# Gate and up as seven block products, and a fixed bound for the scale of h

## The diff under test

Gate and up become block products: `W` and `x` are cut into 2 x 2 blocks, from which four sums each are formed, and seven products of a half by a half replace eight. A unit is one half of the gate and up columns for 1024 tokens; one token tile of 128 from each half of a batch makes the two block columns, so that a product is 2 x 3 matmuls of 128x128 by 128x512. The loops are unrolled: 32 units, each with seven pairs of products (gate, up) and then four down tiles of the step before. VectorE adds the products, ScalarE takes the silu, GpSimd multiplies h and forms the low halves. The sums of the weights and their low halves are formed on GpSimd, and the maximum of a matrix goes over DRAM to all partitions. `h` is scaled by a fixed bound (`H_BOUND`) and no maximum of it is taken.

```diff
+            for q in range(2, UNITS):
+                s, i = q // 2 - 1, q % 2
+                products1(q)
+                products6(q)
+                products2(q)
+                products7(q)
+                products5(q)
+                products4(q)
+                products3(q)
+                for t in range(i * 4, i * 4 + 4):
+                    down(s, t)
+            for t in range(8):
+                down(STEPS - 1, t)
```

TensorE's waits, and one product:

```diff
+            def product(q, w, p, ps, fresh, done):
...
+                for k in range(2):
+                    a, b = wfh[e % 2][w][:, form_w, k, rows], wfl[e % 2][w][:, form_w, k, rows]
+                    nc.tensor.matmul(ps[:], a, xh[:, form_x, k, tok], start=(fresh and k == 0), stop=False,
+                                     skip_group_check=True)
+                    nc.tensor.matmul(ps[:], a, xl[:, form_x, k, tok], start=False, stop=False, skip_group_check=True)
+                    last = nc.tensor.matmul(ps[:], b, xh[:, form_x, k, tok], start=False, stop=(k == 1),
+                                            skip_group_check=True)
+                last.then_inc(done[p], 1)
...
+            def products5(q):
+                pe.wait_ge(silu11, q + 1)
+                product(q, 0, "p5", ps_g[q % 2], True, g_mm)
+                pe.wait_ge(h11_ready, q + 1)
+                product(q, 1, "p5", ps_u[q % 2], True, u_mm)
```

ScalarE's order in a unit, and what it does for the weights (`weights_in(q)` gives a gate matrix in the third unit of an expert, an up matrix in the fourth, and a down matrix in the first):

```diff
+            def w_in_place(n):
+                act.wait_ge(w_scaled, n + 1)
+                nc.scalar.activation(raw[:], raw[:], ACT.Copy, scale=scale[:, n:n + 1]).then_inc(raw_scaled, 1)
...
+            def w_high_sums(n):
+                e, w = n // 3, n % 3
+                act.wait_ge(w_summed, (e * 2 + w) * 4 + 4)
+                nc.scalar.copy(wfh[e % 2][w][:, WS1:WS4 + 1], sums_view(e % 2, w)).then_inc(wh_sums, 1)
...
+            for q in range(2, UNITS):
+                first_products(q)
+                n = weights_in(q)
+                if n is not None and n % 3 < 2:
+                    w_in_place(n)
+                    w_high_blocks(n)
+                    w_high_sums(n)
+                elif n is not None:
+                    w_in_place(n)
+                    w_high_down(n)
+                gate11(q)
+                high11(q)
+                gate22(q)
...
```

GpSimd's sums and its order in a unit:

```diff
+            def w_sums(n):
...
+                nc.gpsimd.tensor_tensor(s[:, 0], a21, a22, ALU.add).then_inc(w_summed, 1)
+                nc.gpsimd.tensor_tensor(s[:, 2], a11, a21, ALU.subtract).then_inc(w_summed, 1)
+                pool.wait_ge(w_summed, done + 1)
+                nc.gpsimd.tensor_tensor(s[:, 1], s[:, 0], a11, ALU.subtract).then_inc(w_summed, 1)
+                pool.wait_ge(w_summed, done + 3)
+                nc.gpsimd.tensor_tensor(s[:, 3], a12, s[:, 1], ALU.subtract).then_inc(w_summed, 1)
...
+                if n is not None and n % 3 < 2:
+                    w_sums(n)
+                    w_low_blocks(n)
+                    w_low_sums(n)
+                elif n is not None:
+                    w_low_down(n)
+                hidden11(q)
+                hidden22(q)
+                hidden21(q)
+                hidden12(q)
```

VectorE's order in a unit:

```diff
+                sum_u2(q)
+                hidden11(q)
+                sum_w(q)
+                sum_22(q)
+                sum_21(q)
+                sum_12(q)
+                n = weights_loaded_in(q)
+                if n is not None:
+                    weights_maximum(n)
+                for t in range(i * 4, i * 4 + 4):
+                    combine(s, t)
```

More of the change, by code:

```diff
@@ L50, in build @@
     NT = NB * CT
[L51 to L56, removed]
+    GB = 4
+    GROUPS = NB // GB
+    HALF = GB * P
+    STEPS = E * GROUPS
+    UNITS = STEPS * 2
+    NW = 3 * E
+    assert L == P and T == 512 and D == T and F == 512 and CT == 2 and GROUPS == 2 and HALF == 512
     x_v = x.rearrange("b (j p) t -> b p j t", p=P)
@@ L101, in build @@
[L101 to L110, removed]
+        rank = sb("rank", [P, NT, E])
+        total = sb("total", [P, 6, NT])
+        wr_raw = sb("wr_raw", [P, KD, E])
+        wr2 = sb("wr2", [P, KD, 2, E], F16)
@@ new lines, in build @@
+        wrh, wrl = wr2[:, :, 0, :], wr2[:, :, 1, :]
+        am = sb("am", [P, NW + 1])
+        am_row = sb("am_row", [P, 2, P])
+        am_all = sb("am_all", [P, NW + 1])
+        pow2 = sb("pow2", [P, NW + 1])
+        scale = sb("scale", [P, NW + 1])
+        unscale = sb("unscale", [P, NW + 1])
+        h_scale = sb("h_scale", [P, E])
+        h_unscale = sb("h_unscale", [P, E])
+        coef = sb("coef", [P, E, NT])
+        wset = [sb(f"wset{i}", [P, 36864 // 2], F16) for i in range(2)]
@@ new lines, in build, with form_view, down_view @@
+        FORM = 2 * 256
+        MAT = 7 * FORM
+        def form_view(par, w, low):
+            at = (2 * w + low) * MAT
+            return wset[par][:, at:at + MAT].rearrange("p (s k n) -> p s k n", s=7, k=2)
+        def down_view(par, low):
+            at = 4 * MAT + low * KF * D
+            return wset[par][:, at:at + KF * D].rearrange("p (k n) -> p k n", k=KF)
+        wfh = [[form_view(par, w, 0) for w in range(2)] for par in range(2)]
+        wfl = [[form_view(par, w, 1) for w in range(2)] for par in range(2)]
@@ new lines, in build, with sums_view @@
+        wdh = [down_view(par, 0) for par in range(2)]
+        wdl = [down_view(par, 1) for par in range(2)]
+        raw = sb("raw", [P, KD, F])
+        def sums_view(par, w):
+            at = (2 * MAT, 4 * MAT)[w]
+            return wset[par][:, at:at + 4096].bitcast(F32).rearrange("p (s k n) -> p s k n", s=4, k=2)
+        slot_h = sb("slot_h", [P, 8, HALF], F16)
+        slot_l = sb("slot_l", [P, 8, HALF], F16)
+        tiles = sb("tiles", [P, 7, HALF])
+        tg = [tiles[:, n] for n in (0, 1, 2)]
@@ new lines, in build, with slot @@
+        tu = [tiles[:, n] for n in (3, 4, 5)]
+        th = tiles[:, 6]
+        TX, TY, TZ = range(3)
+        def slot(s, a, i, b):
+            return (b * 4 + i * 2 + a) if s % 2 == 0 else (i * 4 + b * 2 + a)
+        in1 = tiles[:, 0:2]
+        in2 = tiles[:, 2:4]
+        thetaT = tiles[:, 4]
+        phi = tiles[:, 5]
+        prob = slot_h[:].rearrange("p s n -> p (s n)").bitcast(F32).rearrange("p (j t) -> p j t", t=T)
+        probT = slot_l[:].rearrange("p s n -> p (s n)").bitcast(F32).rearrange("p (j t) -> p j t", t=T)
@@ L274, in build @@
         BIAS_LOADS, GATES_LOADS, SMALL_LOADS = 3, 3, 5
[L276 to L283, removed]
-        block = stack.enter_context(nc.Block())
[L289 to L299, removed]
@@ L305, in steps, with since @@
[L305 to L312, removed]
+        LAST_TURN = NB + 4
+        def since(eng, signal, value):
+            if value > 0:
+                eng.wait_ge(signal, value)
@@ new lines, in turns, with unit, weights_in, weights_loaded_in @@
+        def turns(turn):
+            for i in range(-1, LAST_TURN + 1):
+                turn(i, lambda k, i=i: 0 <= i - k < NB)
+        def unit(q):
+            s = q // 2
+            return s, s // GROUPS, s % GROUPS, q % 2
+        def weights_in(q):
+            e, k = q // 4, q % 4
+            n = {2: 3 * (e + 1), 3: 3 * (e + 1) + 1, 0: 3 * e + 2}.get(k)
+            return n if n is not None and 3 <= n < NW else None
+        def weights_loaded_in(q):
+            e, k = q // 4, q % 4
+            n = {1: 3 * (e + 1), 2: 3 * (e + 1) + 1, 3: 3 * (e + 1) + 2}.get(k)
+            return n if n is not None and n < NW else None
@@ L314, in _, with acc_tile, proj_w, ps_out @@
+        def acc_tile(s, t):
+            return ((s % GROUPS) * GB + t % GB) * CT + t // GB
+        def proj_w(which, k):
+            return projT[:, 2 * which + k, :]
+        def ps_out(i, j):
+            return bank[3] if j == 0 or i >= NB else bank[2]
+        pl = [lend(10, 3)[:, n * NT * E:(n + 1) * NT * E].rearrange("p (n e) -> p n e", e=E) for n in range(10)]
+        Z, EXPZ, INH, DIST, W, FB, T1, T2, M1, M2 = range(10)
+        block = stack.enter_context(nc.Block())
         @block.sync
@@ L335, in _ @@
                     .then_inc(small_loaded, 16)
-            sp.dma_start(gamma[:], ln_gamma).then_inc(small_loaded, 16)
-            sp.dma_start(beta[:], ln_beta).then_inc(small_loaded, 16)
+            load_raw(0)
+            sp.dma_start(gamma, ln_gamma).then_inc(small_loaded, 16)
+            sp.dma_start(beta, ln_beta).then_inc(small_loaded, 16)
             load_x(1)
+            sp.wait_ge(wr_am, 1)
+            sp.dma_start(scratch[NW].rearrange("(p a) -> p a", a=1), am[:, NW:NW + 1]).then_inc(wr_stored, 16)
+            sp.wait_ge(wr_stored, 16)
+            sp.dma_start(am_row[:, 1], scratch[NW].partition_broadcast(P)).then_inc(wr_am_all, 16)
+            all_maximum(0)
             load_in2(1)
             load_x(2)
[L341 to L360, removed]
+            load_in2(2)
+            load_x(3)
+            load_raw(1)
+            load_in2(3)
+            load_x(4)
+            all_maximum(1)
+            load_in2(4)
+            load_x(5)
```

(286 more changed lines are left out.)

764 lines of the change are left out of this document (418 added, 346 removed).

## The computation

```python
gate = jnp.einsum('btd,edf->betf', x, Wg)
up = jnp.einsum('btd,edf->betf', x, Wu)
h = jax.nn.silu(gate) * up
e_out = jnp.einsum('betf,efd->betd', h, Wd)
out = jnp.einsum('bte,betd->btd', weights, e_out)
```

## Where the time went without the edit

| | us |
|---|---|
| median of three runs | 1214.53 (1211.56 to 1215.13) |
| span of the profiled execution | 1210.0 |
| TensorE busy | 1151.8 (95%) |
| VectorE busy | 639.6 (53%) |
| ScalarE busy | 286.0 (24%) |
| GpSimd busy | 81.2 (7%) |

### Its profile

One profiled execution on the slowest core, in us unless ns is written; L12 is line 12 of the kernel. 1 busy time (PEld: TensorE's weight loads), 2 busy tenths in 40 slices (PEclk: granted clock), 3 DMA queues, 4 the chain that ended last, 5 costly groups with the idle time before them and its releaser, 6 DMA issues.

```text
span 1210.0 us, 13842 instructions
## 1 busy us (share of the span) xinstructions
PE 1151.8 (95%) x5320; PEld 540.5 (45%) x5320; DVE 639.6 (53%) x1068; ACT 286.0 (24%) x349; POOL 81.2 (7%) x116
## 2 busy tenths in 40 slices
PE   4777988799999999999999999999999999999998
PEld 2444554344444444444444444444444444444443
DVE  2768986486435643465335533563366336633334
ACT  2336544313111311131112211131113111311110
POOL 0413341100000000000000000000000000000000
PEclk9897999899999999999999999999999999999999
DMA  2402100200200020002000200020002000000001
GB/s 87 174 35 70 52 1 2 105 1 1 105 1 1 1 105 2 1 1 105 1 1 1 105 1 2 1 105 1 1 1 105 1 1 1 1 1 1 36 35 70
DMA packets 22056, 39.65 MB, mean 33 GB/s; under 512 B 2672, under 2 KB 3312, under 8 KB 22000
## 3 DMA queue, kind: packets, MB, share of 16 engines
q1 hardware_dynamic: 20864, 38.29, 8.9%
q10 hardware_dynamic: 1136, 0.53, 0.2%
HBM read 34.62 MB, written 4.19 MB: 32 GB/s over the span
## 4 chain that ended last, share of the span: by engine, by line
PE 89%; issue 5%; DVE 4%; ACT 1%; POOL 1%; DMA 0%; POOLq 0%; ACTq 0%; DVEq 0%; SPq 0%
PE bank L1082 18%; PE bank L1083 18%; PE bank L1084 18%; PE bank L1102 9%; PE bank L1104 9%; PE bank L1103 9%; PE bank L995 1%; PE bank L1047 1%; PE bank L1005 1%; PE bank L958 1%; PE bank L983 1%; PE bank L962 1%; DVE wh L747 1%; PE bank L1014 0%; PE bank L1025 0%
## 5 line engine op out<-in xcount | busy, mean ns | idle before, releaser
L1082 PE MATMUL bank<-xh,wh 128*128 128x512 f16 x1024 | 389.7, 381 | 5.6 <-ACT silu L534 4.2
L1083 PE MATMUL bank<-xl,wh 128*128 128x512 f16 x1024 | 389.6, 380 | 0.0
L1084 PE MATMUL bank<-xh,wl 128*128 128x512 f16 x1024 | 389.5, 380 | 0.0
L644 DVE SCALAR_TENSOR_TENSOR hbuf<-bank,unscale,silu 128x512 f32<-128x512 f32 x128 | 96.1, 751 | 376.5 <-PE bank L1084 373.7
L534 ACT ACTIVATE silu<-bank,unscale 128x512 f32<-128x512 f32 x128 | 87.8, 687 | 613.9 <-PE bank L1084 613.8
L1102 PE MATMUL bank<-wh,hh 128*128 128x512 f16 x512 | 194.1, 379 | 0.8 <-DVE acc L900 0.8
L1103 PE MATMUL bank<-wl,hh 128*128 128x512 f16 x512 | 194.0, 379 | 0.0
L1104 PE MATMUL bank<-wh,hl 128*128 128x512 f16 x512 | 194.0, 379 | 0.0
L1082 PEld LDWEIGHTS bank<-xh,wh 128*128 128x128 f16 x1024 | 100.6, 98 | 128.8 <-ACT silu L534 4.7
L1083 PEld LDWEIGHTS bank<-xl,wh 128*128 128x128 f16 x1024 | 100.5, 98 | 121.9 <-issue 2.6
L1084 PEld LDWEIGHTS bank<-xh,wl 128*128 128x128 f16 x1024 | 100.5, 98 | 121.8 <-issue 1.6
(11 more groups left out here) (130 smaller groups left out, 647.8 us busy)
## 6 DMA issues: line engine op xcount, KB each, us to landing
wraw<-in_L_ffn_Wg_dram SPq DMA_DIRECT2D x8, 1024.0 KB, 5.3
wraw<-in_L_ffn_Wu_dram SPq DMA_DIRECT2D x8, 1024.0 KB, 7.6
wraw<-in_L_ffn_Wd_dram SPq DMA_DIRECT2D x8, 1024.0 KB, 10.4
acc<-in_x_dram SPq DMA_DIRECT2D x8, 512.0 KB, 4.6
out_dram<-acc SPq DMA_DIRECT2D x16, 256.0 KB, 2.0
wh<-in_ctx_dram SPq DMA_DIRECT2D x7, 512.0 KB, 3.5
wh<-in_ctx_dram ACTq DMA_DIRECT2D x1, 512.0 KB, 4.4
gamma<-in_L_xattn_ln_gamma_dram SPq DMA_DIRECT2D x1, 256.0 KB, 5.9
```

The source lines that it names most:

```text
L644: nc.vector.scalar_tensor_tensor(hbuf[:, f], ps_up[f % 2][:], unscale[:, WEIGHTS + par, 1:2], silu[:, f % 2], ALU.mult, ALU.mult).then_inc ...
L1082: nc.tensor.matmul(ps[f % 2][:], a, xh[:, k, tok], start=(k == 0), stop=False)
L1083: nc.tensor.matmul(ps[f % 2][:], a, xl[:, k, tok], start=False, stop=False)
L1084: last = nc.tensor.matmul(ps[f % 2][:], b, xh[:, k, tok], start=False, stop=(k == KD - 1))
```

## On the chip

New time over old: 1.212, so slower.

The changed kernel takes 1471.5 us (median of 4 runs, 1469.2 to 1472.2), the kernel before 1213.9 us. The ratio is 1.212, with a 95% interval of 1.210 to 1.214: the change makes the kernel slower by 258 us.

The account below looks back on a forecast made before the run. The prediction took TensorE as the bound: 1214.5 us less 82 us of matmuls gives 1133, plus 42 us of stalls 1175, plus 5 us for clock and start 1180 us; range 1138 to 1222.

Parts of the forecast that it names:

- The step that failed: In each unit, VectorE's 11 us and GpSimd's 9 us of added passes mostly fit beside TensorE's 28 us.
- The 82 us of matmuls: In the expert layer's gate and up products, 384 fewer matmuls at 0.213 us each take 82 us off.
- The stall of 3 us in 14 units: In units preparing gate or up weights, the fifth product pair waits 3 us for the first silu, 42 us in all.
- Clock and start: Clock lost around some silu stalls, and routing standing alone before the third unit: 5 us added for both.
- The way to slower: GpSimd's sums late in 14 units: 8.5 us each with clock, 119 us, ending about 1250 us; slower given 0.11.

## Looking back

### Why the prediction was wrong

- **The main cause.** The kernel is slower because ScalarE could not write h into its slots until the down tiles at the end of the same unit had read them, so that three of a unit's four silus and all its high halves of h slid into the next unit and held TensorE there. TensorE waited 161 us for ScalarE's copy of a unit's first gate product, 31 times, and ran at half clock after such a wait (granted clock 0.50 in the 4 us behind one of 5.4 us). Putting the down tiles early in the unit, with the same work, took the time from 1471.5 to 1268.9 us; doubling the slots in the old order, with the low half of h left out of the result to make room, took it to 1275.4 us. That is some 200 of the 258 us.
- **The step that failed** is the forecast that most of the added work fits beside TensorE, since "each result has the length of another product pair, 2.6 us, before it is needed". That looked at when results are needed. It did not look at when the place for a result becomes free. ScalarE takes its work in order, so one write that waits 20.4 us for a slot holds all that stands behind it, and the copy for the next unit came 5.4 us late.
- **The 82 us of matmuls** were right: 4224 matmuls are left, and the steady rate was 0.213 us each. They were on the path that sets the end of the old kernel. In the new one TensorE is 80% busy instead of 95%, and in the chain of work that ended last GpSimd has 32% of the span and ScalarE 7%, while TensorE fell from 89% to 7% (46% of that chain stands without a releaser in the profile).
- **The stall of 3 us in 14 units**, the first silu behind the rounding of the weight sums, was foreseen with the right cause, and 42 us forecast stand against 47.6 us in the trace. That the size is so near is luck: the forecast took the scale of the matrix as ready. In the changed kernel it is, because the slots make ScalarE late. With the slots freed, by early down tiles or by a second set, ScalarE waited for the scale and these 14 stalls took 73 us, 5.2 us each. The price was higher than the wait as well: with ScalarE's rounding of the sums moved behind the silu alone, the kernel took 1404.7 us, 67 us less.
- **Clock and start** were put at 5 us together. The start alone is 53 us longer (264.1 us of it are not explained by matmuls of the expert layer, against 211.5 us), and 11.6 us of that are one wait behind the routing in the third unit. What is left of the account, about 83 us, is put down to the clock: from the first down tile on its mean is 0.91 against 1.00, and some 370 matmuls start 0.43 us apart instead of 0.22 us, about 79 us.
- **The way to slower** that was named, GpSimd's sums running late and 1250 us, had the right side with another mechanism. GpSimd's four sums took 5.1 us, as forecast. A late GpSimd shows only when the waits for the copy and for the silu are both taken away: with the down tiles early and the sums rounded behind the silu the kernel took 1230.3 us and waited 23.6 us for GpSimd's low halves of h. So even without the main cause the change did not pay in any order tried: there the gain of 82 us is spent on a start that is 25 us longer, 50 us of smaller waits, and clock (0.964 over the span against 0.984).

What the parts of the start cost was not tried. The trace shows another part: the second batch of the attention waited 15.6 us for its context, against 6.4 us before. In the new order of the DMA queue that load stands behind two round trips of a maximum over DRAM.

### What to carry to other kernels

For every producer check two waits, for its input and for its output's place; the second is set by the last reader, and moving a reader to the end of a stretch moves the release there as well. When an engine takes its work in order, put such a write behind everything that other engines need soon, or free its place early. A wait that recurs with the same length in every turn of a loop, here 5.4 us, 29 times from the first down tile on, can be a sign of such a buffer: the Trainium skill, "Trainium Kernel Development and Optimization", section Best Practices, says that consistent bubbles can mean that SBUF or PSUM ran out. The runs agree: a second set of slots, for which the low half of h had to make room, took the wait for the copy from 160.9 to 4.9 us.

### What the runs showed of the hardware

A wait of TensorE cost more than its length. After one of 5.4 us the granted clock was 0.50 for the next 4 us, the lower of the two levels, and 0.78 in the 4 us after that; 25 matmuls stand in those 8 us, where about 38 run at full clock (0.213 us each). Taking away 47.6 us of waits for the silu, by moving ScalarE's rounding of the sums alone, gave 67 us. The Trainium skill, "TensorE: Matmul & The Clock Gate", section "HAM oscillation — how this bites in real kernels", describes the same pattern with waits for DMA: the engine falls to half clock in each gap and starts every stretch of work cold. This case's windows agree (0.50 right behind the wait), with an engine's wait in place of a DMA's.

GpSimd's passes kept their length although it was busy 41% of the span instead of 7%: the groups of its float32 passes over 512 elements in the expert layer average 1.26 to 1.30 us, against 1.27 us for such a pass in the kernel before. VectorE was busy 39% of the span meanwhile.
